# Two expert stages: 64-slot tiles on 64x64 quarters, one-hot ends, weights in memory order

## The diff under test

Both stages: the layer-norm rows that the tiles are filled with are written in the order in which the weights' features lie in memory (feature 2p+m instead of 96m+p), so an expert's weights come in contiguous pieces, three in the first stage and four in the second (with the third weight counted). The results of the last two tiles (in the first stage: the last two pairs) are no longer scattered: a one-hot matrix of their slots (with the gate in it in the second stage) is built by VectorE, transposed by TensorE and multiplied with the results in PSUM. The token rows in memory are filled with zeros beforehand, so that rows that are not scattered add nothing.

First stage: slots are counted in tiles of 64, at most 16, taken in 8 pairs. The array is used as four 64x64 quarters: row half g and column half i, the 192 features as three blocks of 64. A ninth weight buffer is added.

```diff
+H = 64
+M1_HALVES = (T + E * (H - 1)) // H
+M1_TILES = (M1_HALVES + 1) // 2
+KB = D // H
 M2_TILES = (2 * T + E * (P - 1)) // P
...
 DW = 2 * P
-M1_BUFS, M2_BUFS = 8, 6
-W_LOADS = 5
+M1_BUFS, M2_BUFS = 9, 6
+W_LOADS = (3, 4)
 AHEAD = 4
...
-                sp.dma_start(up[0:DH, 0:2 * hid], w12[:, 0, :]).then_inc(S[f"d_wb{b}"], 16)
-                sp.dma_start(up[DH:P, 0:2 * hid], w12[0:lo, 1, :]).then_inc(S[f"d_wb{b}"], 16)
-                sp.dma_start(up[0:REM, 2 * hid:3 * hid], w12[lo:DH, 1, 0:hid]).then_inc(S[f"d_wb{b}"], 16)
-                sp.dma_start(up[REM:P, 2 * hid:3 * hid], w12[lo:DH, 1, hid:2 * hid]).then_inc(S[f"d_wb{b}"], 16)
+                    w12 = w12[bass.ds(e, 1)].rearrange("e q n -> (e q) n")
+                    w3 = w3[bass.ds(e, 1)].rearrange("e p c n -> (e p) c n")
+                if m == 0:
+                    pieces = [(up[H * g:H * g + H, :].rearrange("p (k n) -> p k n", k=KB),
+                               w12[:, g * hid:(g + 1) * hid].rearrange("(k q) n -> q k n", q=H)) for g in range(2)]
+                else:
+                    pieces = [(up[:, 0:2 * hid], w12[0:P, :])]
+                    pieces += [(up[REM * g:REM * g + REM, 2 * hid:3 * hid], w12[P:D, g * hid:(g + 1) * hid])
+                               for g in range(2)]
+                for dst, src in pieces:
+                    sp.dma_start(dst, src).then_inc(S[f"d_wb{b}"], 16)
                 sp.dma_start(down[:], w3).then_inc(S[f"d_wb{b}"], 16)
...
+            for m in range(2):
+                for k in range(MOE[m]["k"]):
+                    y = token_y[m][k * TPAD:(k + 1) * TPAD, :].rearrange("(t p) d -> p t d", p=P)
+                    load(y, zeros[m].unsqueeze(1).broadcast_to([P, TT, D]), "d_zero")
             for j in range(6):
...
-                    pool.wait_ge(S["a_y"], j + 1 + before)
...
+                    pool.wait_ge(S["v_y" if m == 0 else "a_y"], j + 1)
                     g.indirect_dma_start(
                         token_y[m], bass.IndirectOffsetOnAxis(ap=row_id[:, j:j + 1], axis=0),
                         ysb[m][:, j % 2, :], None).then_inc(d_y[j % 2], 16)
...
-                    if j >= 1:
+                    if j == 0:
+                        pool.wait_ge(S["d_zero"], 48)
+                    elif j <= n - KEPT:
                         scatter(j - 1)
-                scatter(n - 1)
...
+                if m == 0:
+                    first = ps[:, 6, 0:KB * P].rearrange("p (k t n) -> p t k n", k=KB, t=2)
+                    a.copy(xh[:, 0], first[:, 0]).then_inc(S["a_gt"], 1)
+                    a.copy(xh[:, 1], first[:, 1]).then_inc(S["a_f1"], 1)
+                    for j in range(n):
+                        silu(j, 0)
+                        if j >= 1:
+                            result(j - 1)
+                        if j + 1 < n:
+                            gathered(j + 1)
+                        else:
+                            act.wait_ge(S["p_oh"], 2)
+                            a.copy(kept_at[0][:, 0], ps[:, 6, :].bitcast(BF16)[:, 0:T]).then_inc(S["a_oh"], 1)
+                        silu(j, 1)
...
                 def normalised(t):
+                    to, row = dst[:, t, :], src[:, t, :]
+                    if choose is not None:
+                        to, row = to.rearrange("a (p m) -> a m p", m=DM), row.rearrange("a (m p) -> a m p", m=DM)
...
-                    v.tensor_scalar(dst[:, t, :], src[:, t, :], mv[:, t, 0:1], rstd[:, t:t + 1],
+                    v.tensor_scalar(to, row, mv[:, t, 0:1], rstd[:, t:t + 1],
...
+                def both_rows(j):
+                    dve.wait_ge(S["a_yh"], j + 1)
+                    if j >= 2:
+                        dve.wait_ge(d_y[j % 2], j // 2 * 16)
+                    v.tensor_tensor(ysb[m][:, j % 2, :], y_low[:], ps[:, 5, 0:D], ALU.add).then_inc(S["v_y"], 1)
+                def last_units(l):
+                    u = float(n - KEPT + l)
+                    link(v.tensor_scalar(slot_k[:, l, 0:K], slotf[:, 0:K], u, None, ALU.subtract))
+                    for k in range(K):
+                        for t in range(TT):
+                            if K == 1:
+                                ins = v.tensor_scalar(one_last[m][:, l, k, t, :], pos_r[:], slot_k[:, l, k, t:t + 1],
+                                                      None, ALU.is_equal)
+                            else:
+                                ins = v.tensor_scalar(one_last[m][:, l, k, t, :], pos_r[:], slot_k[:, l, k, t:t + 1],
+                                                      gate[:, k, t:t + 1], ALU.is_equal, ALU.mult)
+                    if K == 1:
+                        ins.then_inc(S["v_ol"], 1)
+                        return
+                    link(ins)
+                    v.tensor_tensor(one_last[m][:, l, 0], one_last[m][:, l, 0], one_last[m][:, l, 1], ALU.add)                        .then_inc(S["v_ol"], 1)
...
-                dve.wait_ge(S["d_yg"], 32)
-                v.scalar_tensor_tensor(out=h[0:rows, t, :], in0=yg[0][0:rows, 0, t, :],
+                dve.wait_ge(S["p_cmb"], t + 1)
+                v.scalar_tensor_tensor(out=h[0:rows, t, :], in0=ps[0:rows, TILE_BANK[t], 0:D],
                                        scalar=gate[0:rows, 0, t:t + 1], in1=h[0:rows, t, :],
                                        op0=ALU.mult, op1=ALU.add).then_inc(S["v_h"], 1)
...
+            for t in range(TT):
+                rows = P if t < TT - 1 else LAST
+                dve.wait_ge(S["p_cmb"], TT + t + 1)
+                dve.wait_ge(S["v_h"], 5 * TT + t + 1)
+                v.tensor_tensor(h[0:rows, t, :], h[0:rows, t, :], ps[0:rows, TILE_BANK[t], 0:D], ALU.add)\
+                    .then_inc(S["v_h"], 1)
...
+                def across(j):
+                    pe.wait_ge(S[f"d_xg{j}"], rows_gathered(0, j))
+                    pe.wait_ge(S["a_gt"], j)
+                    pe.wait_ge(S["a_f1" if j == 1 else "v_gt"], max(j - 1, 1))
+                    for c in range(KB):
+                        for s in range(2):
+                            rows = slice(H * s, H * s + H)
+                            for i in range(2):
+                                ins = mm(ps[H * i:H * i + H, 6 + s, c * H:c * H + H], xg[rows, j, H * c:H * c + H],
+                                         ident[rows, rows], start=True, stop=True)
+                    ins.then_inc(S["p_gt"], 2)
...
+                def up_half(j, s):
+                    t = 2 * j + s
+                    up = wbuf[0][t % M1_BUFS][0].rearrange("p (k n) -> p k n", k=KB)
+                    b, loads = weight_loads(0, t)
+                    pe.wait_ge(S[f"d_wb{b}"], loads)
+                    if s == 0:
+                        pe.wait_ge(S["a_gt"], j + 1)
+                    else:
+                        pe.wait_ge(S["a_f1" if j == 0 else "v_gt"], max(j, 1))
+                    if j >= 1:
+                        pe.wait_ge(S["v_ht"], 2 * (j - 1) + s + 1)
+                    for c in range(hid // P):
+                        for k in range(KB):
+                            for g in range(2):
+                                rows = slice(H * g, H * g + H)
+                                for i in range(2):
+                                    col = c * P + H * i
+                                    ins = mm(ps[H * i:H * i + H, 2 * s + g, c * H:c * H + H], up[rows, k, col:col + H],
+                                             xh[rows, t, k, :], start=(k == 0), stop=(k == KB - 1))
+                    ins.then_inc(S["p_gu"], 1)
...
+                def down_pair(j):
+                    pe.wait_ge(S["v_ht"], 2 * j + 2)
+                    if j >= 1:
+                        pe.wait_ge(S["a_yh"], j)
+                        pe.wait_ge(S["v_y"], j)
+                    else:
+                        pe.wait_ge(S["v_id"], 1)
+                    for c in range(hid // P):
+                        for g in range(2):
+                            rows = slice(H * g, H * g + H)
+                            for i in range(2):
+                                dn = wbuf[0][(2 * j + i) % M1_BUFS][1]
+                                ins = mm(ps[H * i:H * i + H, 4 + g, 0:D], ht[rows, j % 2, i, c * H:c * H + H],
+                                         dn[rows, c, :], start=(c == 0), stop=(c == hid // P - 1))
+                    ins.then_inc(S["p_y"], 1)
...
+                def kept_across(l):
...
+                    for t in range(TT):
+                        k = P if t < TT - 1 else LAST
+                        if m_ == 0:
+                            ins = nc.tensor.transpose(ps[:, 6 + l, :].bitcast(BF16)[:, t * P:t * P + k],
+                                                      one_last[0][0:k, l, 0, t, :], identb[0:k, 0:k])
+                            continue
+                        at = ps[:, 6, t * P:t * P + P] if t < TT - 1 else ps[:, 7, 0:LAST]
+                        ins = nc.tensor.transpose(at, one_last[1][0:k, l, 0, t, :], ident[0:k, 0:k])
```

(144 more changed lines are left out.)

76 lines of the change are left out of this document (49 added, 27 removed).

## The program it belongs to

```python
# first expert layer, x = layer_norm(h)
max_prob, max_ind = max(route), argmax(route)        # route = softmax(x @ router_w + router_b)
for e in range(8):
    oe = silu(xe @ w1[e]) * (xe @ w2[e]) @ w3[e]     # w1, w2: 192x512, w3: 512x192
    out += where(max_ind == e, oe, 0)
h = h + out.astype(bfloat16) * max_prob
# second expert layer, x = layer_norm(h): top 2 of 8, hidden width 768
for e in range(8):
    out += (silu(x @ Wg[e].T) * (x @ Wu[e].T)) @ Wd[e].T * w_e
h = h + out
```

## The kernel as it stood

| what | before |
|---|---|
| time, median of 3 runs | 395.5 us |
| profiled execution: time, span | 400.8 us, 399.1 us |
| TensorE matmul busy | 343.4 us, 86% |
| VectorE, ScalarE, GpSimd busy | 44%, 34%, 25% |
| chain that ended last, by engine | PE 74%, DVE 9%, ACT 6%, DMA 5% |
| chain, the three expert lines (L1604, L1629, L1616) | 15%, 13%, 9% |
| mean DMA rate | 149 GB/s |

### Profiler output for the unedited kernel

One profiled execution on the slowest core, in us unless ns is written; L12 is line 12 of the kernel. 1 busy time (PEld: TensorE's weight loads), 2 busy tenths in 40 slices (PEclk: granted clock), 3 DMA queues, 4 the chain that ended last, 5 costly groups with the idle time before them and its releaser, 6 DMA issues.

```text
span 399.1 us, 7081 instructions
## 1 busy us (share of the span) xinstructions
PE 343.4 (86%) x2758; PEld 288.1 (72%) x2758; DVE 176.7 (44%) x475; ACT 134.7 (34%) x278; POOL 101.1 (25%) x132
## 2 busy tenths in 40 slices
PE   5999949859787999984998889879899999999960
PEld 3999926458567999971456565666799999999950
DVE  3886765945651222215587854358221212222113
ACT  4996323333403222231269143331322222222110
POOL 4398433000022443220200502000432323221110
PEclk9999988966876999996969999997999999999995
DMA  7933239950291695007000999420269999999304
GB/s 261 349 72 76 64 92 248 246 128 0 84 239 50 188 253 143 12 16 191 13 0 12 258 270 244 109 62 6 67 174 283 269 263 275 239 233 228 84 30 133
DMA packets 28707, 59.51 MB, mean 149 GB/s; under 512 B 10081, under 2 KB 15234, under 8 KB 28674
## 3 DMA queue, kind: packets, MB, share of 16 engines
q1 hardware_dynamic: 26274, 53.48, 52.2%
q0 software_dynamic: 2400, 5.57, 5.1%
HBM read 55.12 MB, written 3.92 MB: 148 GB/s over the span
## 4 chain that ended last, share of the span: by engine, by line
PE 74%; DVE 9%; ACT 6%; DMA 5%; issue 4%; POOL 1%; SPq 0%; DVEq 0%; POOLq 0%; ACTq 0%
PE ps L1604 15%; PE ps L1629 13%; PE ps L1616 9%; PE ps L1353 8%; PE ps L1345 6%; PE ps L1412 5%; PE ps L1418 3%; DMA xg<-token_x,src_id 2%; DMA yg<-token_y 2%; PE ps L1547 2%; PE ps L1580 2%; PE ps L1467 1%; PE ps L1759 1%; DMA token_y<-ysb,row_id 1%; PE ps L1712 1%
## 5 line engine op out<-in xcount | busy, mean ns | idle before, releaser
L1604 PE MATMUL ps<-xgt,wup 128*128 128x128 f32 x576 | 70.7, 279 | 2.0 <-DVE ht L1190 1.6
L1604 PEld LDWEIGHTS ps<-xgt,wup 128*128 128x128 f32 x576 | 69.2, 195 | 2.6 <-issue 2.5
L1190 DVE TENSOR_TENSOR ht<-sg,ps 128x384 f32<-128x384 f32 (+1 forms) x56 | 27.8, 497 | 77.6 <-ACT sg L768 75.6
L597 POOL DMA_INDIRECT xg<-token_x,src_id x26 | 25.3, 972 | 137.7 <-DVE src_id L1160 86.7
L1629 PE MATMUL ps<-wdn,ht 128*128 128x192 f32 x288 | 53.8, 335 | 0.0
L1629 PEld LDWEIGHTS ps<-wdn,ht 128*128 128x128 f32 x288 | 46.1, 190 | 3.1
L1345 PE MATMUL ps<-busy 128*128 128x512 bf16 x108 | 37.3, 469 | 11.3 <-DVE h L1205 6.8
L604 POOL DMA_INDIRECT token_y<-ysb,row_id x28 | 27.5, 981 | 67.6 <-ACT ysb L775 67.6
L768 ACT ACTIVATE sg<-ps 128x384 f32<-128x384 f32 (+1 forms) x56 | 24.8, 445 | 49.9 <-PE ps L1616 49.1
L1616 PE MATMUL ps<-xgt,wup 64*128 64x128 f32 x576 | 40.6, 286 | 0.0
L1353 PE MATMUL ps<-weff,xp 128*128 128x193 f32 x240 | 40.0, 328 | 0.0
(11 more groups left out here) (295 smaller groups left out, 488.3 us busy)
## 6 DMA issues: line engine op xcount, KB each, us to landing
wup<-in_m_w SPq DMA_DIRECT2D x16, 576.0 KB, 8.0
wup<-in_m_w SPq DMA_DIRECT2D x48, 192.0 KB, 9.1
wdn<-in_m_w SPq DMA_DIRECT2D x16, 576.0 KB, 12.6
wup<-in_m_w SPq DMA_DIRECT2D x12, 384.0 KB, 5.7
wup<-in_m_w SPq DMA_DIRECT2D x36, 128.0 KB, 6.3
wdn<-in_m_w SPq DMA_DIRECT2D x12, 384.0 KB, 8.4
xw<-in_xw SPq DMA_DIRECT2D x2, 784.0 KB, 10.1
wall<-in_w_sh SPq DMA_DIRECT2D x2, 768.0 KB, 8.6
```

What stands on the lines that cost most here:

```text
L597: g.indirect_dma_start(xg[:, j, :], None, token_x[m], bass.IndirectOffsetOnAxis(ap=src_id[:, j:j + 1], axis=0))\
L1190: v.tensor_tensor(ht[:, j % 2, s, 0:half], sg[:, s, 0:half], ps[:, 2 * s + 1, 0:half], ALU.mult)\
L1604: mm(ps[:, 2 * s + g, c * P:c * P + P], up[:, col:col + P], xgt[:, 0, j * P:j * P + P], start=(c == 0), stop=False)
```

## On the chip

New time over old: 1.028, so slower.

The changed kernel takes 409.6 us (median of 10 runs, 405.63 to 415.05); the kernel before, timed beside it, 397.3 us. Over the runs of each kernel that lie in the faster of the program's two states, the ratio is 1.028, 95% interval 1.023 to 1.034: slower by about 11 us. The profiled execution of before (400.8 us) lies above its median and that of after (409.2 us) does not, so their spans, 399.1 and 407.5 us, are compared part by part and not as a whole.

What follows compares the result with a forecast made beforehand. The prediction took TensorE to bound the first expert stage: 395.5 + 19 (pairs) - 5 - 4 (ends), about 405 us, then 404 because a little of the first pair runs during the gather; range 381 to 421 us.

Steps and rivals of the forecast that it cites:

- TensorE bounds the stage: First expert stage: tiles follow with no gap, 4.37 us each, twelve 52.4 us, about 55 us with transposes of gathered rows.
- A pair of 64-slot tiles takes 9.3 us of TensorE: First stage: 5.6 us up, 0.7 across at 29 ns a record, 3.0 down with two quarters overlapping.
- Eight pairs cost 19 us more than twelve tiles: First stage: eight pairs at 9.3 us each take 74 us, 19 us more than before.
- The rival: First stage: four quarters overlap at 14 ns a record, sixteen weight loads hold 48 us; about 379 us; over 1% faster 0.31.
- The ends get shorter by 5 us in stage one and 4 in stage two: Ends of both stages: one-hot matmuls replace scatter and reload waits of 6.3 and 10.8 us, saving 5 and 4 us.
- Zero fills and fewer weight pieces: Fills lie in earlier DMA time; fewer weight pieces save nothing where TensorE is the bound; no term in the sum.

## Review

### Why the time came out as predicted and the reason did not

The main cause of the slower time is that TensorE was left without instructions in the first expert stage. On 64x64 quarters a pair of tiles has 248 records, each with a weight load, where a full tile had about 40 with weight loads of their own; the instructions come in blocks of 16 KB, which last about 128 records, and the next block landed too late, later still under weight traffic. In the stage 15 such blocks landed where 4 did before, and TensorE stood idle for about 27 us with nothing to wait for in the program; every one of these gaps ended 1.3 to 1.7 us after a 16 KB packet of the instruction queue had landed. The queue's packets in the stage (packets, MB, share of 16 engines), before and after:

```profile
q8 instruction: 4, 0.07, 0.5%
```

```profile
q8 instruction: 15, 0.25, 1.4%
```

Without the quarters, and with all else of the change, the kernel took 386.3 us, 0.972 of before; with them 1.028.

- **"TensorE bounds the stage": right before, wrong after.** The prediction took from the chain of before that the stage's time follows from TensorE's work, and it had no term for the supply of instructions. Before, 56.0 of 56.4 us were matmuls. After, only 47.8 of 75.8 us were. Work went down by 8 us, the stage went up by 19.4. The page of before had a sign of it: a wait of 4.2 us with no releaser among the attention's 16-column matmuls, which ended 1.3 us after an instruction packet landed.
- **"A pair of 64-slot tiles takes 9.3 us of TensorE: 29 ns for an up or across record, and two of the four quarters overlapping in the down matmul": this step failed.** The price came from a shape that moves 36 columns, and the overlap from the order of the two records of an fp32 matmul. Where a block had arrived and the clock was full, the records took 16.5 ns up, 41 ns down and 15 ns across: 192 x 16.5 + 32 x 41 + 24 x 15 ns = 4.8 us a pair. A full record of 128 columns takes 111 ns, so a serial one of 64 columns would take 56 ns, and 56 / 16.5 is 3.4: nearly all four quarters overlap. The Trainium skill ("TensorEngine Tiling (Array Packing)", Key Properties) says that different tiles can load weights and multiply in parallel; the trace agrees, with 16.5 ns where one after the other would be 56.
- **"Eight pairs cost 19 us more than twelve tiles": the size was right by chance.** The stage grew by 19.4 us, but as 8 us less work, though at a lower clock, and some 28 us of idle time, nearly all of it between blocks. With the weights from the tenth 64-slot tile on left unloaded the kernel took 390.9 us and the stage 56.7 us, as long as before, with TensorE busy for only 41.7 us: from 136 to 170 us every block ended in a gap of 0.6 to 1.7 us, and a new one began every 3.3 to 3.9 us. With the weights loaded, from 143 to 176 us, it was every 5.0 to 8.8 us.
- **The rival, "all four quarters overlap at 14 ns a record, until sixteen weight loads hold the stage at some 48 us, so 379 us": right on the quarters, wrong on the limit.** It named the next bound as the weights, with 48 us for which it gives no working. When the bytes of those late weights were copied to a place for which nothing waits, the idle time came back (25.8 us around the stage, against 17.3 without the traffic) and the kernel took 405.6 us against 390.9. So weight traffic hurts by delaying instructions, not by weights being late.
- **"The ends get shorter by 5 us in stage one and 4 in stage two, since one-hot matmuls replace the scatter and the reload": right and somewhat small.** From the last down matmul to the transposed rows of the next part the chain took 192.84 - 177.82 = 15.0 us before and 208.17 - 199.57 = 8.6 after, 6.4 saved. After stage two, 399.1 - 385.8 = 13.3 became 407.5 - 400.64 = 6.9 (before, the last down matmul is taken to end 2.15 us after 383.61). The transposes that are added inside the stages take 0.93 us in the first and two times 0.64 us in the second. The kernel without the quarters shows about 11 us of gain in the timed runs (1 - 0.972 of 397 us). The scatter and reload had also left TensorE idle for 6.8 us; the 14 filler matmuls after it (on zeros, to keep the engine busy) took 5.39 us then, 3.13 us now.
- **Not in the sum: a later start.** The first gathered rows landed at 123.81 us instead of 121.35; the one-hot matmuls of the first tile took 4.39 instead of 3.88 us, the gather 6.17 instead of 5.04. That is 2.5 us. In the three other kernels with pairs of 64-slot tiles the same rows landed between 119.8 and 122.6 us, so much of it differs from run to run; it was not tried alone.
- **Zero fills and fewer weight pieces: no cost or gain seen apart.** Both are in the kernel without the quarters (386.3 us), whose gain is about what the ends explain.

The Trainium skill ("Runtime: NRT & Kernel Launch", Instruction fetch mechanics) says that instructions are refilled in 16 KiB blocks of 256 instructions, each fetched while the one before runs, at a cost that is mostly hidden. The block size agrees with the packets (0.56 MB / 34 = 16 KB) and with the 127 records, each with its weight load, between gaps. "Mostly hidden" holds for the 128-slot tiles, where no such gap shows; for the quarters these runs show 14 to 27 us in the stage that are not hidden.

Where the time of a late block goes can be read from the packets. A packet moved for 0.9 to 1.4 us, with traffic or without, and TensorE went on 1.2 to 1.7 us after it. What varies is when it starts: with the late weights left unloaded 1.0 to 1.6 us after TensorE began the block before it (136 to 170 us), with the weights loaded 2.2 to 5.7 us after (143 to 171 us). What stays open is when a block is asked for, and why not earlier.

### What to carry to other kernels

When a change splits matmuls into many small ones, count instructions as well as columns: divide the records of a stretch by 128 (where each has a weight load of its own) and ask whether a 16 KB block can arrive in the time that 128 of them take, with the DMA load of that stretch. Here a block came every 3.3 to 3.9 us with the late weights left unloaded and every 5.0 to 8.8 us while they were loaded. The quarters use one up in 2.1 to 4.1 us and ran dry in both cases; full tiles, at 4.37 us for 40 records, use one up in about 14 us (128 x 4.37 / 40) and never ran dry in the expert stages. A gap with no releaser, in the middle of a group and at a fixed count of instructions, which ends soon after a packet of the instruction queue, is the sign of it.

### What the runs showed of the hardware that was not expected

- Quarters of 64x64 with fp32 data ran at 16.5 ns a record at full clock, 64 columns each, close to the 14 ns that a fourfold overlap would give (a quarter of half of 111 ns, an estimate); 64x128 halves with the same 64 columns took 57 ns, about what one after the other would take, and 64x128 halves with 128 columns 1.09 us / 16 = 68 ns.
- Memory-to-memory copies of the weights lengthened the gaps nearly as much as the weight loads did: 25.8 us of them against 30.1, and 17.3 with neither.
- Even with the DMA engines three quarters idle (a share of 0.25, the late weights left unloaded) a block came no sooner than every 3.3 us.
- The granted clock was 0.94 on average in the stage before, 0.82 after, and 0.91 with the late weights left unloaded and shorter gaps. That gaps lower it is not shown: in a kernel with half the up instructions it was 0.50 from 122 to 164 us although TensorE was busy nearly all the time; why is open.
